# Taking q.Wk out of PSUM at the head of its slots, and a layer-norm chain behind the last row sum

### Which function is being tuned?

```python
def _layernorm(x, axis=-1, eps=1e-05): ...           # (x - mean) / sqrt(var + eps)

def _L0_xattn_ref(x, context, Wq, Wk, Wv, Wo):       # H = 16 heads of 64
    q = (x @ Wq).reshape(B, L, H, DH).transpose(0, 2, 1, 3)
    k = (context @ Wk).reshape(B, R, H, DH).transpose(0, 2, 1, 3)
    v = (context @ Wv).reshape(B, R, H, DH).transpose(0, 2, 1, 3)
    scores = jnp.einsum('bhld,bhrd->bhlr', q, k) * SCALE
    attn = jax.nn.softmax(scores, axis=-1)
    out = jnp.einsum('bhlr,bhrd->bhld', attn, v)
    ...
    return out @ Wo

x = x + _L0_xattn_ref(_layernorm(x), ctx_1024, Wq, Wk, Wv, Wo)
x = x + _L0_attn_ref(_layernorm(x), ...)
x = x + _L0_ffn_ref(_layernorm(x), ...)
```

### What was edited?

`take_qk` on ScalarE and VectorE goes from the end of slots 8 and 11 to their head. The layer-norm chain of the first seven tiles of x for the self attention (`means`, `roots`, `inverse_roots`, group 2) goes from the end of the last slot of unit position `NU` to the next slot; on VectorE it stands there behind the last row-sum piece, `accumulate(u0 - 2, NC - 1)`.

```diff
@@ ScalarE, slot(i, u0, c)
+                if next_qk(u0) and c in (8, 11):
+                    take_qk(i + (u0 + 1) // 4, qk_half(u0), c // 11, (ps_x, ps_y))
                 if finished(u0) and c == 2:
                     act.wait_ge(pv_done, i * (4 * NC) + NC * (u0 - 1))
...
-                if next_qk(u0) and c in (8, 11):
-                    take_qk(i + (u0 + 1) // 4, qk_half(u0), c // 11, (ps_x, ps_y))
                 if u0 == 0 and c == 1:
                     roots(1, slice(1, NT))
-                if u0 == NU and c == NC - 1:
+                if u0 == NU + 1 and c == 0:
                     roots(2, slice(0, NT - 1))
@@ VectorE, slot(i, u0, c)
+                if next_qk(u0) and c in (8, 11):
+                    take_qk(i + (u0 + 1) // 4, qk_half(u0), c // 11, (ps_x, ps_y))
                 if c == 0 and weighed(u0):
...
                 if c == 0 and finished(u0):
                     accumulate(u0 - 2, NC - 1)
+                if u0 == NU + 1 and c == 0:
+                    dve.wait_ge(x1_stats_ready, NT - 1)
+                    means(range(NT - 1))
+                    inverse_roots(2, range(NT - 1))
...
-                if next_qk(u0) and c in (8, 11):
-                    take_qk(i + (u0 + 1) // 4, qk_half(u0), c // 11, (ps_x, ps_y))
...
-                if u0 == NU and c == NC - 1:
-                    dve.wait_ge(x1_stats_ready, NT - 1)
-                    means(range(NT - 1))
-                    inverse_roots(2, range(NT - 1))
```

### Where does the old version spend its time?

The page is one execution under the profiler, slowest core; times in us unless marked ns, Lnnn a source line. Parts: engine busy times, 40 slices in busy tenths (PEclk is TensorE's granted clock), DMA queues, the critical chain, the costliest instruction groups (busy, mean ns, idle before and its releaser), DMA issues. The chain is left out here.

```text
span 1695.6 us, 27289 instructions
## 1 busy us (share of the span) xinstructions
PE 1640.0 (97%) x8912; PEld 1296.5 (76%) x8912; DVE 1224.9 (72%) x1747; ACT 987.9 (58%) x1671; POOL 958.2 (57%) x622
## 2 busy tenths in 40 slices
PE   5899999999999999999999999999999987999999
PEld 4677778777777787777777777778777764788888
DVE  3777776777687778777777777777777886956555
ACT  3666666666566666666666666666666661444332
POOL 2567565756575657565656565656565764842120
PEclk9999999999999999999999999999999998989999
DMA  5202020202010101010111110111011002001110
GB/s 184 78 10 69 10 69 10 69 10 69 12 59 20 57 22 50 23 54 24 47 32 48 32 48 32 47 32 48 31 48 32 20 1 80 1 20 38 56 37 25
DMA packets 59337, 70.20 MB, mean 41 GB/s; under 512 B 3632, under 2 KB 58304, under 8 KB 59200
## 3 DMA queue, kind: packets, MB, share of 16 engines
q1 hardware_dynamic: 59200, 68.49, 12.8%
HBM read 67.43 MB, written 1.05 MB: 40 GB/s over the span
## 5 line engine op out<-in xcount | busy, mean ns | idle before, releaser
L269 POOL TENSOR_TENSOR pT_lo<-pex,pT_hi 128x512 fp32r<-128x512 f32 (+1 forms) x416 | 590.6, 1433 | 207.5 <-ACT pT_hi L335 205.1
L329 ACT ACTIVATE sT<-ps_s 128x512 f32<-128x512 f32 (+1 forms) x416 | 247.7, 595 | 463.6 <-DVE smax L466 380.7
L435 DVE TENSOR_TENSOR acc<-acc,pex 128x512 f32<-128x512 f32 (+1 forms) x352 | 371.5, 1055 | 0.0
L553 PE MATMUL ps_s<-qk_hi,ctxT_hi 128*128 128x512 f32 (+1 forms) x832 | 342.1, 411 | 15.8 <-DVE qk_lo L409 10.7
L466 DVE TENSOR_TENSOR smax<-ps_s,smax 128x512 f32<-128x512 f32 (+1 forms) x352 | 241.5, 686 | 152.4 <-PE ps_s L553 150.8
L567 PE MATMUL ps_o<-pT_hi,ctx_hi 128*128 128x512 f32 (+1 forms) x832 | 334.0, 401 | 4.6 <-POOL pT_lo L269 3.4
L553 PE MATMUL ps_s<-qk_lo,ctxT_hi 128*128 128x512 f32 (+1 forms) x832 | 330.0, 397 | 0.0
L567 PE MATMUL ps_o<-pT_lo,ctx_hi 128*128 128x512 f32 (+1 forms) x832 | 329.6, 396 | 0.0
L553 PE MATMUL ps_s<-qk_hi,ctxT_lo 128*128 128x512 f32 (+1 forms) x832 | 329.2, 396 | 0.0
L567 PE MATMUL ps_o<-pT_hi,ctx_lo 128*128 128x512 f32 (+1 forms) x832 | 327.8, 394 | 0.0
L455 DVE TENSOR_TENSOR pex<-sT,ps_m 128x512 f32<-128x512 f32 (+1 forms) x416 | 277.5, 674 | 15.3 <-PE ps_m L592 14.8
(11 more groups left out here) (160 smaller groups left out, 1899.7 us busy)
## 6 DMA issues: line engine op xcount, KB each, us to landing
ctx_raw<-in_ctx_dram SPq DMA_DIRECT2D x64, 384.0 KB, 3.8
ctxT_raw<-in_ctxT_dram SPq DMA_DIRECT2D x48, 384.0 KB, 3.8
w_raw<-in_experts_dram SPq DMA_DIRECT2D x10, 768.0 KB, 4.8
ctxT_raw<-in_ctxT_dram SPq DMA_DIRECT2D x16, 449.0 KB, 3.5
ctx_raw<-in_ctx_dram SPq DMA_DIRECT2D x16, 65.0 KB
wq<-in_Wq_dram SPq DMA_DIRECT2D x1, 1024.0 KB, 5.5
wkT<-in_WkT_dram SPq DMA_DIRECT2D x1, 1024.0 KB, 8.1
wv<-in_Wv_dram SPq DMA_DIRECT2D x1, 1024.0 KB, 9.1
```

Source lines behind the costliest of these rows:

```text
L269: pool.tensor_tensor(pT_lo[0:w, m0 % NH_, :], pex[0:w, m0 % NP_, :], pT_hi[0:w, m0 % NH_, :].bitcast(F32), ALU.subtract).then_inc(lo_done, 1)
L329: act.activation(sT[0:w, c, :], ps_s[0:w, BANK[c], :], ACT.Copy).then_inc(s_ready, 1)
L435: dve.tensor_tensor(acc[0:wk, :], q, p, ALU.add).then_inc(acc_done, 1)
L553: last = pe.matmul(ps_s[0:w, BANK[c], :], a[:, t, keys(c)], b[:, u0 % 2, t, u0 // 2 % 2, :], start=t == 0 and k == 0, stop=t == KT - 1 and ...
```

### How fast was the old version?

| | |
|---|---|
| median of three runs | 1696.5 us |
| profiled execution: its time, its span | 1697.43 us, 1695.6 us |
| TensorE busy (matmuls) | 1640.0 us, 97% |
| VectorE busy | 1224.9 us, 72% |
| ScalarE busy | 987.9 us, 58% |
| GpSimd busy | 958.2 us, 57% |
| the low part of qk, one of two per half (L409) | 0.68 to 0.69 us |
| the high part of qk, one of two per half (L302) | 0.58 to 0.59 us |

### Did it help?

Faster: a run takes 1.0% less time than it did.

The kernel takes 1680.03 us with the change (median of four runs, 1678.86 to 1681.48) against 1697.36 us before (median of the runs of the same sitting, 1696.08 to 1698.75): 17.3 us less, a ratio of 0.9898 with a 95% interval of 0.9881 to 0.9915.

The account below looks back on a forecast made before the run. The prediction took TensorE, busy 97% of the span, to bound the cross attention. From 1696.5 us it took off 5 us for the qk copies and 4 us for the layer-norm chain: 1687.5 us, between 1681 and 1693.5.

Parts of the forecast that it names:

- the term for the qk copies: Cross attention, unit ends between 100 and 1380 us: TensorE's waits for the low part of qk go, 5 of 6.6 us gained.
- a wait that might come back at the last running maximum: Unit ends: part of the qk gain may return as this wait, made a little later; 5 of 6.6 us taken.
- The layer-norm term: End of cross attention: chain behind the last row sum saves 2.6 us of wait and 1.2 of slow matmuls, about 4.
- The mechanism for the qk copies: Slots 8 and 11: VectorE's two idle times fall together at the head, low part done one maximum and one sum earlier.
- The way to the other side: Some 30 halves: head copies delay subtraction and exponential, 15 us on top of the 4 saved, 1707 us; slower: chance 0.05.

### Why the direction was right and the gain was nearly twice the forecast

The forecast was 1687.5 us (1681 to 1693.5) from 1696.5 us: 5 us less from the qk copies and 4 us less from the layer-norm chain. The measured time is 1680.03 us, 17.3 us less than before. A unit is one of the 32 rounds of 13 slots; a bracket is the idle time that the profile draws ahead of an instruction.

- **Main cause of the measured gain.** TensorE no longer stands at the unit ends for the low part of qk. Fourteen units got 0.48 to 0.84 us shorter, 10.2 us of 17.3 in all, and nearly all units without a qk copy kept their time. The step that made the low part early enough is ScalarE's: with its high parts alone at the head of the slots, and VectorE's order as before, the kernel took 1684.0 us against 1697.4, and the units after the first were as short as with the whole change. With the copies of slot 11 alone at the head, on both engines, it took 1685.1 us; with those of slot 8 alone 1695.2, not clear of noise; with one more instruction, 0.34 us, ahead of the low part the same 14 units grew by 0.33 us each.
- **The step that failed: the term for the qk copies.** The forecast let an idle gap of TensorE count for exactly its bracket, and took 5 us from 6.6 us of brackets between 100 and 1380 us, in which TensorE waits for the low part. It measured 10.2 us there and 2.5 to 4.2 us in the first unit. Three things were wrong in it. First, a bracket is not the whole price of a stop: the 14 stops had 6.6 us of brackets and cost 10.2 us, 0.26 us more each. One such stop, read row by row, has the two parts of it: 0.17 us lie under the drawn end of the matmul before, and the matmul behind the first one comes 0.34 instead of 0.23 us later. Making the low part later showed that this is a fixed price of each of these stops, not a factor: brackets and units then grew alike, by 4.6 and 4.65 us.
- Second, the stretch from 100 us on left out the first unit, where TensorE waited for the low part twice more, 0.43 and 1.85 us. With the whole change but the old order in the first unit, that unit took 30.8 us instead of 28.2; in the trace of the kernel before it took 32.4, because the granted clock fell to 0.57 of full speed behind the wait, the 1.2 GHz level for most of the next 4 us. It fell so in one of the five traces that have this wait.
- Third, the forecast held back 1.6 us for a wait that might come back at the last running maximum. None came: the maximum ended at 1190.30 and was wanted at 1192.00.
- **The layer-norm term came out right, in part by luck.** The chain had stood ahead of the last row sum, for which TensorE waits. The forecast counted 2.6 us of this wait and 1.2 us of slow matmuls behind it, about 4; the chain moved alone saved 3.7 us (1693.7 against 1697.4), and the last stretch shrank from 33.25 to 29.70 us. A rest of 0.6 us of the wait stayed, and the chain fell under the last weighings as foreseen. But the 1.2 us were read from one execution: five traces with this wait have from five slow matmuls to all twelve behind it, and their last stretches take 33.17 to 34.60 us.
- **The mechanism for the qk copies was only half right.** The forecast argued from VectorE's order, by which the low part comes one maximum and one sum earlier. With only ScalarE's high parts moved to the head and VectorE as before, the units after the first took 1303.0 us in all, as little as with the whole change (1303.2; before 1313.2). In the unit end read row by row, VectorE had been standing 0.9 us for a high part that ScalarE made behind a score copy, an exponential and a high part of its slot. A gain from VectorE's own place shows in the first unit alone, where 0.6 us of the wait stay without it.
- **The way to the other side** (the copies at the head hold up the subtraction and so the weighing, 1707 us) did not come, although VectorE's idle time before the low parts did grow, from 35.1 to 54.3 us: TensorE's wait for the low part of the probabilities, which a late weighing would show, went only from 3.4 to 3.5 us.

Together: 10.2 us at the unit ends, 2.5 to 4.2 us in the first unit and 3.55 us at the end give 16.3 to 17.9 us, and 17.3 us were measured.

### What carries over to other kernels?

On an engine that is busy back to back, count the stops as well as their brackets (the idle times that the profile draws): here each of 14 like stops of TensorE cost 0.26 us more than its bracket, so that these short waits were worth half as much again as their sum; the time from one fixed instruction to the same one in the next unit shows the full price. Sum waits over the whole span, the first iteration too: here the wait for the low part was 1.85 us in the first unit and 0.47 us on average in the 14 later ones. Where a chain crosses two engines, look at what the producer does ahead of the piece: one instruction that does not depend on its slot, placed behind three that do, made the next engine late, and moving it alone was enough in all units but the first.

### What did the runs show of the hardware that was not expected?

A stop of TensorE of 1.81 to 1.85 us in the first unit was followed by a granted clock of 0.57 of full speed over the next 4 us in one trace (matmuls 0.43 us apart, 1.6 us lost) and of 1.00 in four others (0.23 us apart). Behind the stop of 2.63 to 2.66 us for the last row sum the clock fell in all five traces that have it, to 0.50 of full speed, the 1.2 GHz level, and stayed there for five matmuls in one trace and for all of the next twelve in two. The Trainium skill, "TensorE: Matmul & The Clock Gate", section "What's actually happening", calls the number of matmuls at the low clock run-variable at the start of a kernel; the traces here show the same of a stop within one.
